# Filling TensorE's waits in a top-k search with short bf16 products instead of float32 ones

### Which function is being tuned?

```python
xf = x.reshape(N, D)                                  # D = 256, E = 8, F = 1024
k = int(CAPACITY_FACTOR * N / E)
route_prob = jax.nn.softmax(xf @ Ws + bs, axis=-1).T
route_vals, routes = jax.lax.top_k(route_prob, k)
xin = xf[routes]
h = jax.nn.gelu(jnp.einsum('ekd,edf->ekf', xin, W1) + b1[:, None, :])
out = jnp.einsum('ekf,efd->ekd', h, W2) + b2[:, None, :]
out = out * route_vals[..., None]
final = jnp.zeros((N, D), dtype=x.dtype).at[routes.reshape(-1)].add(out.reshape(-1, D))
```

### Which lines change?

The helper `unread` becomes `unread_short`: a bf16 product of `blk_ones` (128 x 128) with 8 of its own columns. In each of the 15 rounds 8 of them are put behind the first product and 5 behind the third. Behind the search the numbers are: 2 float32 products become 15 short ones (behind the 5 of the last round), 3 become 25, 5 become 25, between the two lists 6 become 28, behind the second list 4 become 10, between the halves of the first transposes 4 become 15, and behind them 2 become 9.

```diff
-        def unread(products):
+        def unread_short(products):
 
             for _ in range(products):
-                nc.tensor.matmul(banks[2][:, 0:P], ident[:], ident[:], start=True, stop=True)
+                nc.tensor.matmul(banks[2][:, 0:8], blk_ones[:], blk_ones[:, 0:8], start=True, stop=True)
 
             for r in range(SEARCHES):
                 pe.wait_ge(tried_ready, r + 1)
                 t.matmul(banks[1][:, 2:4], blk_ones[:], cnt[:, 2:4], start=True, stop=False)
+                unread_short(8)
                 pe.wait_ge(signs_ready, r + 1)
                 t.matmul(banks[1][:, 2:3], blk_half[:], sgn[:], start=False, stop=False)
                 pe.wait_ge(count_ready, r + 1)
                 t.matmul(banks[1][:, 0:2], blk_ones[:], cnt[:, 0:2], start=False, stop=True).then_inc(count_full, 1)
-            unread(2)
+                unread_short(5)
+            unread_short(15)
             pe.wait_ge(totals_ready, 1)
 
             t.matmul(banks[1][:, 8:10], blk_tri[:], cnt[:, 0:2], start=True, stop=False)
             t.matmul(banks[1][:, 9:10], blk_ones[:], cnt[:, 0:1], start=False, stop=True).then_inc(offsets_full, 1)
-            unread(3)
+            unread_short(25)
             pe.wait_ge(pos_ready, 1)
             t.transpose(banks[0][:, 0:P], keys[:], ident[:]).then_inc(posT_full, 1)
-            unread(5)
+            unread_short(25)
-        UNREAD_LISTS, UNREAD, UNREAD_HALF, UNREAD_LAST = 6, 4, 4, 2
+        UNREAD_LISTS, UNREAD, UNREAD_HALF, UNREAD_LAST = 28, 10, 15, 9
                     if e == 0 and h > 0:
-                        unread(UNREAD_HALF)
+                        unread_short(UNREAD_HALF)
             list_of(0)
-            unread(UNREAD_LISTS)
+            unread_short(UNREAD_LISTS)
             list_of(1)
-            unread(UNREAD)
+            unread_short(UNREAD)
             transposes(EXPERTS[0])
-            unread(UNREAD_LAST)
+            unread_short(UNREAD_LAST)
```

### What did one profiled run look like?

One profiled execution on the slowest core, in us unless ns is written; L12 is line 12 of the kernel. 1 busy time (PEld: TensorE's weight loads), 2 busy tenths in 40 slices (PEclk: granted clock), 3 DMA queues, 4 the chain that ended last, 5 costly groups with the idle time before them and its releaser, 6 DMA issues.

```text
span 345.0 us, 6314 instructions
## 1 busy us (share of the span) xinstructions
PE 318.6 (92%) x2246; PEld 282.3 (82%) x2246; DVE 287.2 (83%) x660; ACT 190.5 (55%) x378; POOL 204.7 (59%) x262
## 2 busy tenths in 40 slices
PE   7988999998989999999999985359999999999995
PEld 7877887775679999999999984249999998999995
DVE  2889799988788988878888878777798899899973
ACT  1676755457655656566665464782417557552430
POOL 3778888862484458888788866615146416524334
PEclk9999999999999999999999997558999999999999
DMA  7970000000000406133240609401148768613222
GB/s 246 372 273 1 3 0 0 2 2 1 0 2 15 137 18 199 34 136 112 104 137 17 213 19 306 150 0 33 32 165 235 200 219 234 169 30 63 30 32 46
DMA packets 23998, 34.40 MB, mean 100 GB/s; under 512 B 1800, under 2 KB 20448, under 8 KB 23840
## 3 DMA queue, kind: packets, MB, share of 16 engines
q1 hardware_dynamic: 20112, 29.36, 25.6%
q0 software_dynamic: 3024, 4.33, 6.9%
q10 hardware_dynamic: 832, 0.32, 0.4%
HBM read 27.71 MB, written 6.29 MB: 99 GB/s over the span
## 4 chain that ended last, share of the span: by engine, by line
PE 70%; DVE 14%; POOL 6%; ACT 5%; issue 3%; POOLq 0%; ACTq 0%; DVEq 0%
PE bank L986 9%; PE bank L988 8%; PE bank L987 8%; PE bank L1829 6%; PE bank L1026 4%; PE q_banks L986 4%; PE q_banks L988 4%; PE q_banks L987 4%; PE bank L1830 3%; PE bank L806 2%; PE q_banks L751 2%; PE bank L769 2%; PE q_banks L1666 2%; ACT signs L1622 2%; POOL acc L422 1%
## 5 line engine op out<-in xcount | busy, mean ns | idle before, releaser
L1921 POOL DMA_INDIRECT out_x<-ybuf,idx x15 | 24.7, 1649 | 40.5 <-DVE ybuf L1947 38.4
L1829 PE MATMUL bank<-W,h_hi 128*128 128x512 f32 x112 | 40.7, 405 | 0.1
L986 PE MATMUL bank<-H,PT_hi 128*128 128x256 f32 x128 | 36.5, 285 | 0.2
L1188 ACT ACTIVATE prob<-prob 128x1024 f32<-128x1024 f32 x16 | 16.9, 1058 | 35.2 <-DVE prob L1372 35.2
L988 PE MATMUL bank<-H,PT_lo 128*128 128x256 f32 x128 | 36.2, 283 | 0.0
L987 PE MATMUL bank<-H,PT_hi 128*128 128x256 f32 x128 | 36.2, 283 | 0.0
L1859 ACT ACTIVATE hbuf<-bank,b_cols 128x256 f32<-128x256 f32 x32 | 13.5, 472 | 36.8 <-PE bank L988 36.8
L1830 PE MATMUL bank<-W,h_lo 128*128 128x256 f32 x112 | 31.4, 280 | 0.0
L1230 POOL TENSOR_TENSOR prob<-prob,rsum 128x1024 f32<-128x1024 f32 (+1 forms) x16 | 28.7, 1798 | 1.6 <-DVE rsum L1349 1.5
L1882 POOL DMA_INDIRECT xg<-xn_rows,idx x16 | 19.7, 1228 | 16.5 <-DVE idx L1980 12.5
L986 PEld LDWEIGHTS bank<-H,PT_hi 128*128 128x128 f32 x128 | 24.5, 191 | 1.4 <-issue 0.7
(11 more groups left out here) (314 smaller groups left out, 1107.3 us busy)
## 6 DMA issues: line engine op xcount, KB each, us to landing
W_raw<-in_L_ffn_W SPq DMA_DIRECT2D x8, 1024.0 KB, 5.3
W_in<-in_L_ffn_W SPq DMA_DIRECT2D x8, 1024.0 KB, 6.3
X<-in_x SPq DMA_DIRECT2D x4, 512.0 KB, 6.4
xn_rows<-xn SPq DMA_DIRECT2D x16, 128.0 KB, 1.7
out_x<-X SPq DMA_DIRECT2D x4, 512.0 KB, 3.7
Wq<-in_L_xattn_Wq SPq DMA_DIRECT2D x1, 1024.0 KB, 11.0
Wk<-in_L_xattn_Wk SPq DMA_DIRECT2D x1, 1024.0 KB, 13.8
Wv<-in_L_xattn_Wv SPq DMA_DIRECT2D x1, 1024.0 KB, 15.1
```

Source lines behind the costliest of these rows:

```text
L986: t.matmul(out_ps, hi, rhs_hi, start=first, stop=False)
L1829: t.matmul(v3(banks[6 + h][:], 2), h_hi[:, f, hs], W2[:, f, :, p], start=f == 0, stop=False)
L1921: g.indirect_dma_start(out_flat, bass.IndirectOffsetOnAxis(ap=idx[:, e, h:h + 1], axis=0), ybuf[:, h], None, bounds_check=last_row, oob_is ...
```

### How fast was the old version?

| | before |
|---|---|
| time, median of 3 runs | 347.81 us (346.92 to 351.26) |
| profiled execution | 347.05 us, span 345.0 us |
| mean granted clock | 0.964 |
| TensorE busy | 318.6 us, 92% |
| VectorE busy | 287.2 us, 83% |
| ScalarE busy | 190.5 us, 55% |
| GpSimd busy | 204.7 us, 59% |

### What was expected?

Where the change acts, the prediction took a serial chain, not TensorE's throughput, to bound the kernel; search 0.5 to 0.8 us, first list 0.3 to 0.5 and keys' transpose 0.2 made 1.0 to 1.5 us, hence 346.5 us, range 344.4 to 350.0.

### Faster or slower?

New time over old: 1.0051, so slower.

| | before | after |
|---|---|---|
| time, median | 347.51 us (22 runs) | 348.71 us (22 runs) |
| ratio to before | | 1.0051, 95% interval 1.0029 to 1.0074 |
| profiled execution | 347.05 us, span 345.0 us | 352.36 us, span 350.3 us |
| mean granted clock | 0.964 | 0.940 |
| TensorE busy | 318.6 us | 325.5 us |

The changed kernel is slower by half a per cent. The ratios in this document are of the executions outside a slow state and are not the quotient of the two medians, which here is 1.0035 (1.20 us). Its profiled execution is one of its longest: the transposition of the probabilities (`ident` with `probs` in the timelines), the last step of TensorE ahead of all changed code, starts at 215.77 us instead of 212.29.

What follows compares the result with a forecast made beforehand.

Steps and rivals of the forecast that it cites:

- that the short products would be seen as activity, and the clock come back after some five rounds: In the search, 13 added products a round were to raise the clock, with ten rounds left to gain 0.5 to 0.8 us.
- the other case: Eight columns are too little activity: the clock stays at half until well inside the first expert, time near 350 us.
- what full clock is worth in the search: Ten rounds, two serial products each, 0.19 us at half clock and perhaps 0.04 less at full: 0.5 to 0.8 us gained.
- a short product: In the rounds' two gaps, each taken as about 0.065 us, so nine need 0.59 us and six 0.39 us.
- the second gap: In a search round, the wait from the third product's start to the next round's first, taken as 0.46 us.
- the new numbers behind the search last as long as the old: Behind the search, apart from the 25 ahead of the first list, the new counts take as long as the old ones.
- less delay behind the search: Ahead of the first list, 25 short products end near 1.6 us against 2.16 for ten old passes: 0.3 to 0.5 us gained.
- the transposition of the keys: Behind the search, the keys' transpose was to gain 0.2 us.
- that the experts behind are bound by TensorE: Behind the changed stage, the FFN is bound by TensorE, so the 1.0 to 1.5 us gained ahead of it goes through.
- The rival for slower: In the rounds, each short product pays a 0.10 us weight load: 1.68 us a round, 8.5 us lost, 356 us; slower by over 2%: 5%.

### Why was the prediction wrong?

The forecast was 346.5 us, a gain of about 1 us; measured were 348.71 us against 347.51, a loss of 0.51% (0.29 to 0.74%).

**The main cause.** Bf16 products of 8 columns do not bring TensorE's clock up, so the change took away what had been bringing it back: the float32 products of 128 columns behind the search. In the kernel before, the granted clock returned to 1.00 at about 235 us, 7 us ahead of the first expert. In the changed kernel it stayed at 0.50 for 4.6 us of the first expert's products (245.75 to about 250.4 us), which are bound by TensorE and ran at half speed. From the first expert's first product to the end took 102.61 us before and 104.55 us after, 1.94 us more. With the short products behind the search alone the kernel took 1.0055 (1.0011 to 1.0099) of the time before; with them inside the rounds alone, 0.9998 (0.9955 to 1.0042).

These two intervals overlap, but the profiles of all eight kernels sort the same way. In the four in which the clock was back ahead of the first expert, the way from there to the end took 102.61 us (before), 103.16 (short products in the rounds alone), 102.70 and 102.81 (four and four, or nine and six, bf16 products of 128 columns in the rounds). In the three with short products behind the search the clock stayed at 0.50 for 4.3 to 5.0 us of the first expert, and the way took 104.41 to 104.78 us.

**The step that failed: that the short products would be seen as activity, and the clock come back after some five rounds.** The forecast named the other case, a clock at half until well inside the first expert and a time near 350 us, and that is what came, with 348.71 us; but it did not take it as the likeliest. Nothing in the profile before had shown narrow products raising the clock. The one thing that it did show was against them: 45 products of one or two columns in the rounds, with the clock at 0.50 throughout, if with TensorE idle for over half of that time. The rise had come among 128-column products. It was not the waits left half empty either: with twice as many short products, and TensorE recorded busy in all of 215 to 220 us, the clock was still 0.50 until about 248.6 us, and the time 1.0045 of before. Busy time in the record is therefore no sign that the clock will rise.

**Mis-sized: what full clock is worth in the search.** The forecast gave up to 0.04 us to each of two serial products in ten rounds, 0.5 to 0.8 us in all, though no row of the profile before has such a product at full clock. With four and four bf16 products of 128 columns in each round the search ran at full clock from about 217 us in the profiled execution, and a round took 1.106 us instead of 1.114. That is 8 ns a round, about 0.1 us for the search, and the kernel took 1.0000 (0.9973 to 1.0026) of the time before. A product of two columns is recorded with 186 ns at half clock (mean in the kernel before) and 177 to 178 ns at full: almost all of its time does not depend on the clock. The Trainium skill, "TensorE: Matmul & The Clock Gate", section "Single matmul latency", puts the constant part of a product's latency at about 183 ns cold and 166 ns warm, which makes 185 and 167 ns with two columns, an estimate; the 186 ns agree, the 177 ns at full clock are 10 ns more. So even where the warming of the search worked, there was next to nothing to win in it. Behind the search more was to be had: from the keys' transposition to the first expert took 8.89 us in that profile and 9.05 with nine and six products in a round, whose clock was up from the search on, against 9.42 before. The times of the nine executions did not show it.

**Mis-sized: a short product.** It was taken as 0.065 us, from the sixteen 10-column products of the first list in 1.10 us. It is 0.027 us at half clock (28 in 0.89 us). The list's products each need weights of their own that are read with a stride, and a load of them is recorded with 163 ns; the warming products read the same contiguous weights, with 106 ns a load. That this is why they are faster was not tried. The Trainium skill, on the same page, section "Wait — 56ns, not 53.3ns?", says that starts never come closer than about 25 ns, however few the columns; 0.027 us agrees. For the rounds this slip cost nothing: the products fit their waits even more easily, and a round stayed 1.11 us (the second gap, taken as 0.46 us, is 0.45 by its two rows). But it also made the forecast that the new numbers behind the search last as long as the old untrue: between the lists 28 short ones took 0.89 us, where the old ones took 1.58.

**Right: less delay behind the search.** 0.3 to 0.5 us were forecast for the first list, which had stood behind ten slow float32 passes. From the transposition of the keys to the list it was 2.26 us before and 1.96 after, 0.30 less. But 0.20 us of it were lost again between that list and the first expert (7.16 us before, 7.36 after), where the transposes now ran at half clock and waited for the gathered rows' DMA. The whole stage became only 0.12 us shorter.

**Mis-sized: the transposition of the keys.** It was to gain 0.2 us and gained 0.02: from the probabilities' transposition to it took 20.68 us before and 20.66 after. It waits for VectorE's keys now (0.83 us of idle time), which did not come sooner.

**Right: that the experts behind are bound by TensorE.** 4.6 us at half clock made the way to the end 1.94 us longer, and that, not the shorter stage, decided the time.

**The rival for slower was wrong.** It priced each short product at a weight load of 0.10 us and a round at 1.68 us. A load is recorded with 0.106 us there, but 28 products with their loads took 0.89 us, 0.027 us each: the records overlap, and one's length is not the distance between products.

**What stays open.** With seven 128-column products in a round the clock stayed down through all 15 rounds, with eight it rose in the fourth. For seven that is one profiled execution. For eight all nine executions had a higher mean granted clock (0.975 to 0.994) than any of the kernel before (0.969 or less), which has the same products behind the search. What the chip weighs between the two was not measured. Width alone did not save the time either: with bf16 products of 128 columns in all the places, the clock came back at 233 us, fell again at 236.4 and was back at 243.2, and the kernel took 1.0040 (1.0003 to 1.0077) of the time before. Its profile shows only 0.4 us of the first expert at half clock, so where the loss arose in its other executions is open. In the profiled executions of the changed kernel and of the one with short products behind the search alone the clock also dips far ahead of the search (0.91 from 90 to 110 us); the cause was not looked for.

### What carries over to other kernels?

Judge a warming product by the granted clock of the stretches behind it, never by how busy it makes TensorE look, and keep the wide ones until a run shows that the replacement raises the clock. Ask first who would profit from the clock: a serial search with products of one or two columns gained 8 ns a round from twice the clock, while 4.6 us of a matmul-bound stage at half clock cost 1.94 us. Look whether the clock, once back, is still up when that stage begins, as it can fall again on the way. Count the warming products at half clock, since they run at half clock until they have worked: nine and six wide ones in a round made the first rounds 0.57 us longer.

### What did the runs show of the hardware?

- Bf16 products of 8 columns start 0.027 us apart at a granted clock of 0.50, and 29 of them in each round of 1.11 us, with 24 to 65 in each wait behind the search, left the clock at 0.50 for over 30 us. The Trainium skill, "TensorE: Matmul & The Clock Gate", section "What's actually happening", lets the granted clock follow how busy the engine has been recently; with TensorE recorded as busy for 5.00 of 5.00 us and the clock at 0.50, this run disagrees if that record is taken as its busy time, and the measurement decides.
- The clock rose with eight 128-column products in a round, recorded with 0.59 us for four, and stayed at 1.00 with the same eight when they took 0.38 us for four. But it was lost within about 2 us where 15 such products were followed by 0.66 us of idle time and sixteen products of 10 columns.
